# The router's logits as 16 further columns of V's and the output's products

**Profiler page.** One profiled execution on the slowest core, in us unless ns is written; L12 is line 12 of the kernel. 1 busy time (PEld: TensorE's weight loads), 2 busy tenths in 40 slices (PEclk: granted clock), 3 DMA queues, 4 the chain that ended last, 5 costly groups with the idle time before them and its releaser, 6 DMA issues.

```text
span 624.8 us, 13477 instructions
## 1 busy us (share of the span) xinstructions
PE 543.4 (87%) x3919; PEld 413.0 (66%) x3919; DVE 390.6 (63%) x1103; ACT 339.0 (54%) x721; POOL 377.5 (60%) x455
## 2 busy tenths in 40 slices
PE   5388999999999999999999899833699999999792
PEld 4255677677667667677667666522588888887582
DVE  2775667787787787787777766223256556565372
ACT  2225665775775766676676666520355555542053
POOL 6625655877877877877877732543156555666153
PEclk9777999999999999999999999957699999999797
DMA  9534344556435435434423550115355555553993
GB/s 292 158 93 113 85 131 113 147 158 167 135 112 144 135 104 148 133 101 129 129 74 111 145 184 27 43 44 183 96 160 165 163 162 168 160 166 103 321 360 134
DMA packets 97319, 88.96 MB, mean 142 GB/s; under 512 B 8576, under 2 KB 87680, under 8 KB 96864
## 3 DMA queue, kind: packets, MB, share of 16 engines
q1 hardware_dynamic: 87920, 67.17, 36.4%
q0 software_dynamic: 6864, 18.82, 9.7%
q10 hardware_dynamic: 2464, 2.11, 1.2%
HBM read 39.63 MB, written 27.10 MB: 107 GB/s over the span
## 4 chain that ended last, share of the span: by engine, by line
PE 66%; DVE 10%; ACT 10%; issue 6%; DMA 3%; POOL 2%; SPq 2%; ACTq 1%; POOLq 0%; DVEq 0%
PE ps_score L1101 11%; PE ps_unit L988 9%; PE ps_score L961 7%; PE ps_max L973 6%; PE ps_unit L1008 6%; PE ps_unit L1115 5%; PE ps_unit L1030 5%; PE ps_unit L993 5%; DVE negmax L702 4%; PE ps_score L1093 3%; ACT x L560 3%; DVE attn L729 2%; PE ps_score L1128 2%; ACT probs L510 2%; PE ps_unit L1023 1%
## 5 line engine op out<-in xcount | busy, mean ns | idle before, releaser
L702 DVE TENSOR_REDUCE negmax<-ps_max 128x2 f32<-128x512 f32 x256 | 169.8, 684 | 48.3 <-PE ps_max L973 48.0
L510 ACT ACTIVATE probs<-ps_score 128x1024 f32<-128x1024 f32 x128 | 130.6, 1024 | 56.5 <-PE ps_score L961 47.6
L484 POOL DMA_INDIRECT ys_dram<-planes,answer_i x79 | 76.0, 962 | 72.1 <-issue 44.7
L973 PE MATMUL ps_max<-stacks 96*128 96x256 bf16 x512 | 100.5, 280 | 12.8 <-DMA stacks<-planes 9.0
L408 POOL DMA_INDIRECT xs_dram<-x,slot_i x64 | 63.4, 991 | 38.9 <-DVE slot_i L753 22.4
L1101 PE MATMUL ps_score<-wgu,V 128*128 x316 | 83.1, 386 | 0.0
L416 POOL TENSOR_TENSOR rope_b<-rope_b,cst 128x512 f32<-128x512 f32 x30 | 38.2, 1273 | 69.0 <-ACT rope_b L519 69.0
L961 PE MATMUL ps_score<-stacks 98*128 98x256 bf16 x512 | 78.3, 276 | 0.7 <-ACT probs L510 0.7
L973 PEld LDWEIGHTS ps_max<-stacks 96*128 96x128 bf16 x512 | 47.3, 100 | 42.0 <-DVE negmax L702 16.1
L1008 PE MATMUL ps_unit<-probs,V 128*32 128x256 f32 x1024 | 69.1, 388 | 2.0 <-ACT rope_b L519 1.7
L988 PE MATMUL ps_unit<-xT_b,wqk 128*128 128x256 f32 x240 | 61.8, 404 | 7.5 <-DMA bqk_sb<-in_bqk 5.6
(11 more groups left out here) (156 smaller groups left out, 984.2 us busy)
## 6 DMA issues: line engine op xcount, KB each, us to landing
stacks<-planes SPq DMA_DIRECT2D x372, 64.0 KB
probs<-xs_dram SPq DMA_DIRECT2D x79, 129.0 KB, 2.2
xT_b<-in_xT SPq DMA_DIRECT2D x16, 256.0 KB, 2.7
wgu<-in_gup SPq DMA_DIRECT2D x8, 512.0 KB
xn<-in_x SPq DMA_DIRECT2D x16, 256.0 KB
stacks<-ys_dram SPq DMA_DIRECT2D x3, 1024.0 KB, 12.5
wgu<-ys_dram SPq DMA_DIRECT2D x3, 1024.0 KB, 14.5
out<-x SPq DMA_DIRECT2D x6, 512.0 KB, 3.7
```

The lines of the kernel that those rows point to most:

```text
L484: pool.indirect_dma_start(out=ys_dram, out_offset=bass.IndirectOffsetOnAxis(ap=answer_i[:, u4:u4 + 1], axis=0), in_=yb[:, u4, :], in_offse ...
L510: nc.scalar.activation(probs[:, slot], ps_score[:, pair % 2], ACT.Exp, scale=SCALE).then_inc(s_exp, 1)
L702: V_.tensor_reduce(negmax[:, :, h // 8, h % 8], ps_max[:, h % 2], X, ALU.max, negate=True).then_inc(s_red, 1)
L973: mm = T.matmul(ps_max[:, head % 2, qt, :], stacks[0:QROWS, b % 3, 0, head, qt * P:(qt + 1) * P], stacks[0:QROWS, b % 3, 1, head, :], star ...
```

**Starting point.**

| what | before |
|---|---|
| time, median of 3 runs | 625.62 us (625.5 to 626.62) |
| profiled execution, its own time | 626.62 us, span 624.8 us |
| PE busy over the span | 543.4 us (87%) |
| DVE, POOL, ACT busy over the span | 390.6, 377.5, 339.0 us (63%, 60%, 54%) |
| stretch 250 to 273 us, about one iteration: PE busy | 22.12 of 23.00 us |
| the same stretch: DVE, POOL, ACT busy | 17.66, 17.93, 15.71 us |
| stretch 388 to 411 us, the pipeline draining: PE busy, granted clock | 18.06 of 23.00 us, 0.83 |
| share of PE in the chain that ended last | 66% (DVE 10%, ACT 10%) |

**Computes.**

```python
a = x + attention(x) @ out_w.T + out_b           # attention: q, k, v with bias, rotary, softmax
x1 = (a - mean(a)) / sqrt(var(a) + 1e-5)
p = sigmoid(x1 @ gate_w.T)                       # 16 logits of each token
p = p / sum(p); w, idx = top_k(p, 2); w = w / sum(w)
y = sum over the two experts e of w[e] * (silu(gate_e) * up_e) @ down_e
out = layernorm(x1 + y)
```

**Modification.** The layer norm's mean is taken out of the gate's weights: the gate is centred (its mean over the features subtracted), which makes the logit of a token the product of the un-normalised sum `a` with the centred gate, times the token's `rstd`. The part of that product that comes from `x` is computed as 16 more columns of V's weights, the part that comes from attention as 16 more columns of Wo (centred gate times Wo, computed once on the chip in iteration 2). `xt`, `x1T` and `lg` are gone. A row of 256 + 16 columns for two token tiles no longer fits one PSUM bank, so `vv` and `op` become two units each, one of each token tile. ScalarE copies the gate's columns of V's products out (`x_gate`), GpSimd adds the bias's part, VectorE adds both parts (`y_gate`), and ScalarE's exponent now reads `y_gate` with `rstd` as scale, one instruction for each tile, in step 7 of the iteration of `op`. VectorE's small routing steps are put at other places of the order.

```diff
 UNITS = [
-    (0, "pv3", 4), (0, "xt", 5), (0, "mt1", 3),
-    (1, "tr0", 4), (1, "tr1", 4), (1, "lg", 5), (1, "ps", 6),
-    (2, "at", 4), (2, "pv0", 3),
+    (0, "pv3", 4), (0, "mt1", 3),
+    (1, "tr0", 4), (1, "tr1", 4),
+    (2, "pv0", 3), (2, "at", 4), (2, "ps", 6),
     (3, "qk0", 0),
-    (4, "op", 4), (4, "pv1", 3),
+    (4, "op0", 4), (4, "pv1", 3), (4, "op1", 4),
     (5, "mt0", 2), (5, "qk1", 0),
-    (6, "vv", 2),
+    (6, "vv0", 2), (6, "vv1", 2),
     (7, "pv2", 3),
 ]
...
+TAKEN_IN = {name: 2 if name[:2] in ("vv", "op") else 1 for name in NAMES}
...
-        N_W_DMA = 5
+        N_W_DMA = 7
...
 # GpSimd, residual(b), after xb = xn + bo_sb
+                was_emptied(pool, b, "vv0")
+                was_emptied(pool, b, "vv1")
+                pool.tensor_tensor(xb_gate[:], x_gate[:, b % 3], bo_gate[:].unsqueeze(1).to_broadcast([P, ST, E]),
+                                   ALU.add).then_inc(s_xgb, 1)
...
-            def v_out(b):
+            def v_out(b, t):
+                name = f"vv{t}"
...
-                empty(b, "vv", V[:, b % 2, :, :, 0:DH], unit("vv").rearrange("p (t h d) -> p t h d", t=ST, h=H))
+                empty(b, name, V[:, b % 2, t, :, 0:DH], unit(name)[:, 0:D].rearrange("p (h d) -> p h d", h=H))
+                if b >= 3:
+                    act.wait_ge(s_xgb, b - 2)
+                empty(b, name, x_gate[:, b % 3, t], unit(name)[:, D:D + E])
...
             def exp_of_logits(b):
-                is_filled(act, b, "lg")
+                was_emptied(act, b, "op0")
+                was_emptied(act, b, "op1")
+                act.wait_ge(s_shift, b + 1)
...
-                nc.scalar.activation(sig[:], unit("lg")[:, 0:ST * E].rearrange("p (t e) -> p t e", t=ST),
-                                     ACT.Exp, scale=-1.0).then_inc(emptied["lg"], 1)
+                for t in range(ST):
+                    nc.scalar.activation(sig[:, t], y_gate[:, t], ACT.Exp, scale=rstd[:, t:t + 1]).then_inc(s_sig, 1)
...
 # ScalarE, step 6 and 7
                         if runs(i, 2):
-                            v_out(i - 2)
+                            v_out(i - 2, 0)
                     elif step == 7:
+                        if runs(i, 2):
+                            v_out(i - 2, 1)
                         if runs(i, 0):
                             high_plane(i, 0)
                         if runs(i, 4):
                             normalise(i - 4)
+                            exp_of_logits(i - 4)
...
-            def add_residual(b):
+            def add_residual(b, t):
...
-                V_.tensor_tensor(y[:], unit("op").rearrange("p (t d) -> p t d", t=ST), xb[:],
-                                 ALU.add).then_inc(emptied["op"], 1)
+                V_.tensor_tensor(y[:, t], unit(name)[:, 0:D], xb[:, t], ALU.add).then_inc(emptied[name], 1)
+                V_.tensor_tensor(y_gate[:, t], unit(name)[:, D:D + E], xb_gate[:, t], ALU.add).then_inc(emptied[name], 1)
...
 # TensorE, fill
-                elif name == "vv":
-                    for t in range(ST):
-                        for k in range(KC):
-                            mm = T.matmul(unit(name)[:, t * D:(t + 1) * D], xT_b[:, b % 4, k, t * P:(t + 1) * P],
-                                          wv[:, k, :], start=(k == 0), stop=(k == KC - 1))
+                elif name[:2] == "vv":
+                    t = int(name[2])
+                    for k in range(KC):
+                        mm = T.matmul(unit(name)[:, 0:D + E], xT_b[:, b % 4, k, t * P:(t + 1) * P], wv[:, k, :],
+                                      start=(k == 0), stop=(k == KC - 1))
...
 # TensorE, iteration 2, step 2
+                        for h in range(KC):
+                            for k in range(KC):
+                                mm = T.matmul(ps_score[:, 1, 2, h * E:(h + 1) * E], wo_turned[:, k, h * P:(h + 1) * P],
+                                              wv[:, k, D:D + E], start=(k == 0), stop=(k == KC - 1))
```

More of the change, by code:

```diff
@@ L42 @@
 _at = 0
-for _name, _n in (("cos", S), ("sin", 2 * S), ("ident", P), ("before", P), ("expert", E),
+for _name, _n in (("cos", S), ("sin", 2 * S), ("ident", P), ("before", P), ("share", P), ("expert", E),
                   ("upto", E * E), ("first", E), ("base", E), ("place", 2), ("lower", 1), ("answer", TILES)):
@@ L82, in runs, with build @@
     return 0 <= i - lag < B
-def build(nc, x, xT, wqkT, wvT, woT, gateT, bqk, bv, bo, gup, down, const, pads, out):
+def build(nc, x, xT, wqkT, wvT, woT, wo_rows, gateT, bqk, bv, bo, bo_rows, gup, down, const, pads, out):
     x_t = x.rearrange("(t p) d -> p t d", p=P)
@@ L108, in build @@
         wqk = sb("wqk", [P, KC, 2 * D])
-        wv = sb("wv", [P, KC, D])
-        wo = sb("wo", [P, KC, D])
+        wv = sb("wv", [P, KC, D + E])
+        wo = sb("wo", [P, KC, D + E])
         gw = sb("gw", [P, KC, E])
@@ L113, in build @@
         bo_sb = sb("bo_sb", [P, D])
+        bo_gate = sb("bo_gate", [P, E])
         xT_b = sb("xT_b", [P, 4, KC, S])
@@ L135, in build @@
         attnT = sb("attnT", [P, KC, S])
-        bv_cols = attnT[:, :, 0:P]
+        bv_cols, bo_cols = attnT[:, :, 0:P], attnT[:, :, P:2 * P]
+        wo_turned = attn[:]
         y = sb("y", [P, ST, D])
@@ L143, in build @@
         x1 = sb("x1", [P, TILES, ROW])
-        x1T = sb("x1T", [P, KC, S])
+        x_gate = sb("x_gate", [P, 3, ST, E])
+        xb_gate = sb("xb_gate", [P, ST, E])
+        y_gate = sb("y_gate", [P, ST, E])
         sig = sb("sig", [P, ST, E])
@@ L220, in build @@
         s_bias, s_bo = sem("v_bias_projected"), sem("out_bias_ready")
+        s_mean, s_wog, s_bog, s_gate = (sem("gate_mean"), sem("gate_by_output"), sem("gate_of_bias"), sem("gate_step"))
+        s_xgb, s_sig = sem("gate_of_x_with_bias"), sem("logits_exp")
         s_cos = [sem(f"cos_product{j}") for j in range(2)]
@@ L265, in wait_bank @@
                         else:
-                            pe.wait_ge(emptied[other], b + 1)
+                            pe.wait_ge(emptied[other], TAKEN_IN[other] * (b + 1))
                     return
@@ L272, in was_emptied @@
         def was_emptied(engine, b, name):
-            engine.wait_ge(emptied[name], b + 1)
-        N_W_DMA = 5
+            engine.wait_ge(emptied[name], TAKEN_IN[name] * (b + 1))
+        N_W_DMA = 7
         STACK_DMAS = 24
@@ L314, in _ @@
             sp.dma_start(cst[:, ROTATION:], const[:, ROTATION:]).then_inc(s_const, 16)
-            for dst, src in ((wv[:], wvT.rearrange("(c p) n -> p c n", p=P)),
-                             (wo[:], woT.rearrange("(c p) n -> p c n", p=P)),
-                             (gw[:], gateT.rearrange("(c p) n -> p c n", p=P)), (bv_cols, bv.rearrange("(c p) n -> p c n", p=P)), (bo_sb[:], bo)):
+            for dst, src in ((wv[:, :, 0:D], wvT.rearrange("(c p) n -> p c n", p=P)),
+                             (gw[:], gateT.rearrange("(c p) n -> p c n", p=P)),
+                             (wo_turned, wo_rows.rearrange("(c p) n -> p c n", p=P)),
+                             (wo[:, :, 0:D], woT.rearrange("(c p) n -> p c n", p=P)),
+                             (bv_cols, bv.rearrange("(c p) n -> p c n", p=P)),
+                             (bo_cols, bo_rows.rearrange("(c p) n -> p c n", p=P)), (bo_sb[:], bo)):
                 sp.dma_start(dst, src).then_inc(s_w, 16)
@@ L322, in _ @@
                     if i >= 3:
-                        sp.wait_ge(filled["vv"], i - 2)
+                        sp.wait_ge(filled["vv1"], i - 2)
                     sp.dma_start(xT_b[:, (i + 1) % 4], xT_c[:, :, (i + 1) * S:(i + 2) * S]).then_inc(s_xT[(i + 1) % 4], 16)
@@ L435, in residual @@
                 if b >= 1:
-                    pool.wait_ge(emptied["op"], b)
+                    was_emptied(pool, b - 1, "op0")
+                    was_emptied(pool, b - 1, "op1")
                 else:
                     pool.wait_ge(s_bo, 1)
+                    pool.wait_ge(s_gate, 4)
                 pool.tensor_tensor(xb[:], xn[:], bo_sb[:].unsqueeze(1).to_broadcast([P, ST, D]),
                                    ALU.add).then_inc(s_xb, 1)
+                was_emptied(pool, b, "vv0")
+                was_emptied(pool, b, "vv1")
+                pool.tensor_tensor(xb_gate[:], x_gate[:, b % 3], bo_gate[:].unsqueeze(1).to_broadcast([P, ST, E]),
+                                   ALU.add).then_inc(s_xgb, 1)
             def scale_and_shift(b):
@@ L446, in scale_and_shift @@
                     pool.wait_ge(s_x1, ST * b)
+                    pool.wait_ge(s_sig, ST * b)
                 pool.tensor_scalar(shift[:], moments[:, :, 0], -1.0, 0.0, ALU.mult, ALU.add).then_inc(s_ve, 1)
@@ L582, in _ @@
                             pv_out(i - 4, 3)
-                        if runs(i, 5):
-                            turned_out(i - 5, "xt", x1T[:])
                         if runs(i, 3):
@@ L593, in _ @@
                                 stack_plane(act, i - 1, 1, 0)
-                        if runs(i, 5):
-                            exp_of_logits(i - 5)
```

(90 more changed lines are left out.)

**After the run.** Change in run time: +1.2%.

The changed kernel takes 633.13 us (median of 4 runs, 631.58 to 635.24), the kernel before 625.56 us beside it: a ratio of 1.0119, 95% interval 1.0097 to 1.0141. It is slower by about 7.6 us. The profiled execution took 635.24 us itself, the longest of the four; its span is 633.4 us.

The account below looks back on a forecast made before the run. TensorE's fixed order was taken to set the pace: some 0.4 us an iteration, 5 us over 13, plus about 3 and twice 1 us in the drain, less 1 to 2 us setup, together about 8 us; 617.5 us, range 606 to 628.

Parts of the forecast that it names:

- the work and waits that went: TensorE, each iteration: turning of x1 to maxima's transposes 0.90 us, logits' matmuls to places 1.22 with 0.42 idle; about 2.5 at most.
- The maxima's transposes slip: Step 7: ScalarE gets an estimated 0.65 us more ahead of the doubled maxima; of 2.5 us won about 1.4 remain.
- V's second unit waits for the second q-k unit's exchange: V's second unit shares that q-k unit's bank; TensorE stands about 0.7 us an iteration, counted as 0.8 in the sum.
- Sixteen more columns cost 0.2 us: The 16 matmuls of V and output get 16 more columns on 256, about 0.2 us an iteration.
- No other wait comes: The iteration's sum, 1.4 - 0.2 - 0.8, counted waits at the maxima's transposes and V's second unit only.
- The setup costs 1 to 2 us: Setup of the gate in iteration 2 was to cost 1 to 2 us once.
- The drain wins about 5 us: About 3 us goes from the last batch's turning, copy and logits; the two batches before give about 1 us each.
- The way to slower: Two ScalarE waits grow over 2.5 us; each iteration 0.4 us longer, about 630 us; slower as a whole had 0.21.

**Why the prediction was wrong.**

It gave 617.5 us, faster by 8 us, with a range up to 628; the kernel takes 633.1 us.

The main cause of the slower time: the change takes work off TensorE, but that work had covered ScalarE, and the cover went with it. TensorE now stands for ScalarE at three places of an iteration, which costs 2.74 us between the starts of its instructions, as much as the work and waits that went (2.77 us). Its idle time rose from 0.88 to 2.32 us, and the iteration grew from 22.89 to 23.58 us. At the largest of the three places ScalarE's list also became 0.73 us longer; ahead of the other two it is the same work as before. With ScalarE's instructions reordered so that these waits mostly go, the changed kernel took 617.1 us, its iteration 22.25 us, with the same arithmetic and the setup still in it; the same reordering left the iteration of the kernel before at 22.90 us.

The iteration, by starts of TensorE's instructions. The work and waits that went were forecast at 2.5 us, and measured 2.77 us (0.90 in step 0, where x1 was turned; 1.87 in step 1, where the logits and the places were). Against that:

- *The maxima's transposes slip, since ScalarE's queue ahead of them grows by an estimated 0.65 us, and 1.4 of the 2.5 us remain.* Right: that queue is 0.73 us longer, the transposes wait 1.29 us, which costs 1.46 us between starts, and 1.3 us remain.
- *V's second unit waits for the second q-k unit's exchange, about 0.7 us of standing, 0.8 in the sum.* Right in kind, a little large: 0.43 us idle, 0.60 us between starts. (An exchange is ScalarE's copy of a q-k unit's two halves, swapped, out of their bank.)
- *Sixteen more columns cost 0.2 us.* Too small: the four half units of four matmuls take 0.92, 0.97, 1.02 and 1.02 us instead of 0.865 each, in all about 0.46 us. Only the first, the output's, is in proportion to the columns (6%); why cut units take longer than that, no run shows.
- *No other wait comes (the sum has two and no third).* This is the step that failed. Cutting the output's unit in two put the second weighting of values (pv1) between its halves, behind four matmuls instead of eight, some 0.8 us nearer to the first q-k unit, whose bank it shares. In the kernel before, the exchange that empties the bank ended at 264.38 and pv1 started at 264.57, so 0.2 us were to spare; 0.8 less 0.2 is the 0.60 us for which pv1 is now idle, and it costs 0.68 us between starts. The prediction looked for this wait at V's unit and not at the other unit cut in the same way. With the exchange put ahead of step 4's exponent, and nothing else changed, the kernel took 622.9 us instead of 633.1, its iteration 22.91 us. No run puts the cover back on TensorE's side, with both halves ahead of pv1.
- Another 0.23 us came in step 3 and was not forecast either: the q-k unit now starts as ScalarE's copy of the turned attention ends (269.45 and 269.51). That it waits for this copy, from the bank that both use, is argued from these two times; the profile shows no idle time there.

Forecast was thus an iteration 0.4 us shorter; the two missed terms are 0.9 us and the columns 0.26 us more, and it came out 0.69 us longer (the terms, with 0.05 us for the places at their new step, add up to 0.71). The exchange is late because ScalarE works its list in order: its input was ready at about 272.4 us, when VectorE's products ended, but it started at 273.22, behind the exponent begun at 272.19 and a doubling of maxima begun at 273.12. The Trainium skill says in "PSUM — Partial Sum Buffer", section "Engine vs sequencer instructions", that ScalarE's queue is strict FIFO; this trace agrees, with that doubling ahead of an exchange whose input had been there for 0.7 us.

The split itself has a plain reason: two tiles of 256 + 16 columns are 544 values. The Trainium skill gives in "PSUM — Partial Sum Buffer", section "Specifications (TRN2)", 512 FP32 values per partition of a bank. No run here tries another division of them.

*The setup costs 1 to 2 us.* Mis-sized: the start is 4.7 us later in the profiled run. With the gate's loads and setup products left out, and its plain weights in the 16 columns, the first transposes come 3.7 us earlier and the kernel takes 630.5 us, so the setup costs about 3 us. Part of it is the clock: TensorE's granted clock was 0.50, its 1.2 GHz level, up to 50 us (0.92 from 40 to 50 us before the change). In the run with the first exchange moved the same setup was there and the clock was full from 42 us on; its first transposes came at 43.73 us instead of 45.32, and 0.3 of these 1.6 us lay already ahead of its first maxima. Some 1.3 of the 4.7 us thus go with the clock of the one execution.

*The drain wins about 5 us.* Right: 6.3 us, of which 3.9 lie, in the last batch, between the layer norm and VectorE's odds, its first step on the new logits.

*The way to slower: two ScalarE waits beyond 2.5 us, because VectorE and GpSimd get small instructions.* It gave 630 us, nearly the time, and the waits did pass 2.5 us (2.74), but by another way: they are three, and their releasers are ScalarE's instructions, neither engine's additions. That its time came near was luck: it had neither the third wait nor the dearer setup.

**What to carry to other kernels.**

In a fixed order of work, an instruction is worth its own time less what it covers: before one is removed, shortened or cut in two, look behind it for every later instruction that shares a buffer with an engine not yet done, and read from the trace how much that one had to spare. A unit cut in two gives each half its own neighbours, so every pair of users of one bank has to be gone through anew, not the one that comes to mind. Where a new wait appears, look at what the waited-for engine does just before: here moving the two short instructions of one exchange (0.84 us) ahead of a long exponent gave back 0.67 us an iteration, with no new wait of TensorE.

**What the runs showed that was not expected.**

- A wait cost TensorE more than its idle time: 0.60 us idle moved the next start by 0.68 us beyond its natural place, 0.43 us by 0.60, and 1.29 us by 1.46. I take the rest to be the overlap with the matmul before, which a late one does not have; no run isolates it.
- Sixteen columns on 256 (6%) went with four matmuls longer by 6% to 18% (0.865 us to 0.92, 0.97 and 1.02 us, by their place in the order). So the columns alone do not account for it.
- The granted clock's rise lay at about 40 us before the change and at 50 us after it, though TensorE was busier between (8.78 and 9.64 of 10 us in the two windows, against 7.17 and 8.15). A stretch of 20 to 30 us with no matmul at all went ahead of it in the changed kernel; the kernel before had 1.01 us of them there. But the three runs of the changed kernel with ScalarE reordered had no matmul there either, and their clock was full from 42 or 44 us on. So the empty stretch does not explain the 50 us, and what does stays open.
- One of ScalarE's copies of 16 columns shows 0.19 us, one of 256 columns 0.37 us. By starts the small one is cheaper: the next instruction begins 0.06 us behind it (260.66 and 260.72), against 0.25 us behind the large one. ScalarE's longer list in step 7 came more from the two small exponents (0.39 us by starts) and from V's second copy (0.25 us) than from the gate's copy.
